# A quantised feed-forward kernel with a rebuilt head: weights laid out on the host, mixing blocks gathered by rows, vectors spread by matmul

### What does this kernel compute?

```python
y = jnp.einsum('bct,bcd->bdt', x, weights[token])          # x: 64 x 32 x 512
h = y.reshape(-1, 512).astype(bfloat16)
def quant(v, inv):                                         # per row
    vs = v.astype(float32) * inv
    s = maximum(max(abs(vs), -1) / 127, 1e-8)
    return clip(round(vs / s), -127, 127), s
qg, sg = quant(h, inv_gate);  qu, su = quant(h, inv_up)
gate = (qg @ w_gate.T) * sg * s_wgate                      # w_gate, w_up: 256 x 512
up   = (qu @ w_up.T) * su * s_wup
mid  = clip(silu(gate) * up, -10, 10).astype(bfloat16)
qi, si = quant(mid, inv_inter)
out = x + ((qi @ w_down.T) * si * s_wdown).reshape(x.shape) # w_down: 512 x 256
```

### What does the change do?

- The host lays the three weights out with the contraction on the partitions, and TensorE reads their upper halves in place; the transposes of weights and the copies of them are gone.
- The host lays out, for each token and each of the four places in a tile, the 32 rows of the block-diagonal matrix, zeros included. The first four tiles (before three) gather 128 such rows of 512 bytes each by an indirect DMA on GpSimd.
- Six vectors come as one row; TensorE spreads five of them with a column of ones, and ScalarE or VectorE copies them out.
- The checks of the weights stand in VectorE's first rounds, and there are three maxima.
- The scales of a tile's input and those of the middle of the tile three before are taken in one pair of operations, behind the product of gate and up. Tile 0 goes in two halves.
- The orders on ScalarE and TensorE differ; there are 44 warm-up products, before 52.

```diff
@@ SyncE
-            sp.dma_start(token_row[:, :], token.unsqueeze(0)).then_inc(row_in, 16)
+            sp.dma_start(places[:, :], token_table).then_inc(places_in, 16)
             load(0)
             load(1)
-            sp.wait_ge(row_in, 16)
-            sp.wait_ge(mix_zero, 1)
-            for t in range(2):
-                for j in range(PER // 2):
-                    early_block(t, j)
+            load_weight(0, w_gate)
+            load_weight(1, w_up)
             load(2)
-            for j in range(PER):
-                early_block(2, j)
-            for vector, dst in ((s_gate, s_in[:, 0, :]), (s_up, s_in[:, 1, :])):
-                sp.dma_start(dst, vector.partition_broadcast(P)).then_inc(scales_in, 16)
+            sp.dma_start(inv_mid[:, :], vectors[:, 2 * T + 2 * I:2 * T + 3 * I].to_broadcast([P, I])).then_inc(mid_in, 16)
             sp.wait_ge(picked_in, 16)
             sp.dma_start(picked_dram, picked[:, :]).then_inc(picked_out, 16)
             load(3)
-            sp.dma_start(raw[0][:, 2, :].rearrange("p (b k) -> p b k", k=I),
-                         w_down.rearrange("(b p) k -> p b k", p=P)).then_inc(w_in[2], 16)
+            load_weight(2, w_down)
             sp.wait_ge(picked_out, 16)
...
-            sp.dma_start(inv_mid[:, :], inv_inter.partition_broadcast(P)).then_inc(mid_in, 16)
-            sp.dma_start(s_out[:, :], s_down.partition_broadcast(P)).then_inc(s_out_in, 16)
@@ GpSimd
+            def pick_rows(t):
+                pool.indirect_dma_start(mix_all[:, t, :], None, mix_rows,
+                                        bass.IndirectOffsetOnAxis(ap=rows_of[:, t:t + 1].bitcast(mybir.dt.uint32), axis=0)
+                                        ).then_inc(early_in[t], 16)
-            pool.dma_start(tokens[:, :], token.unsqueeze(1)).then_inc(token_in, 16)
-            load_weight(0, w_gate)
-            diagonal(0, ident_bf16)
-            load_weight(1, w_up)
+            pool.wait_ge(rows_done, 1)
+            pick_rows(0)
+            pick_rows(1)
             pool.wait_ge(token_in, 16)
             pool.indirect_dma_start(picked[:, :], None, mix_w,
...
+            pick_rows(2)
+            pick_rows(3)
@@ ScalarE
+            act.dma_start(vector_row[:, :], vectors).then_inc(vectors_in, 16)
+            act.dma_start(tokens[:, :], token.unsqueeze(1)).then_inc(token_in, 16)
             act.preload_act_table(ACT.Silu)
...
             for i in range(TILES + 6):
                 if exists(i - 6):
                     qm_out(i - 6)
+                if exists(i):
+                    y_out(i)
                 if exists(i - 2):
                     quantise(i - 2)
...
-                if exists(i):
-                    y_out(i)
@@ VectorE
+            def scales(slot):
+                first, last = (0 if exists(slot) else 2), (3 if exists(slot - LAG) else 2)
+                if exists(slot):
+                    dve.wait_ge(amax_done, slot + 2)
+                if exists(slot - LAG):
+                    dve.wait_ge(amaxm_done, slot - LAG + 1)
+                nc.vector.tensor_scalar(scale[:, slot, first:last], amax[:, slot, first:last], 1.0 / QMAX, LEAST_SCALE,
                                         ALU.mult, ALU.max).then_inc(scale_done, 1)
+                dve.wait_ge(scale_done, scaled(slot))
+                nc.vector.reciprocal(rscale[:, slot, first:last], scale[:, slot, first:last]).then_inc(rscale_done, 1)
...
+            def rest_in(m):
+                dve.wait_ge(w_in[m], 16)
+                nc.vector.tensor_reduce(rest_most[:, m:m + 1], low_bits(raw[0][:, m, :]), AX.X, ALU.max).then_inc(rest_done, 1)
...
             amax_in(1)
-            scale_in(1)
-            weight_out(1)
+            scales(1)
+            rest_in(0)
             for i in range(2, TILES + 6):
...
                 if exists(i - 3):
                     amax_mid(i - 3)
-                if exists(i):
-                    scale_in(i)
-                if exists(i - 3):
-                    scale_mid(i - 3)
                 if exists(i - 2):
                     intermediate(i - 2)
+                if i < TILES + LAG:
+                    scales(i)
+                if exists(i - 2):
                     clip(i - 2)
-                if i == TILES:
-                    rest_in_gate_up()
-                if i == TILES + 1:
-                    rest_in_down()
-                if i == TILES + 3:
+                if i in (2, 3):
+                    rest_in(i - 1)
+                if i == TILES + 4:
                     raise_flag()
@@ TensorE
+            def spread_row(n, first, last):
+                nc.tensor.matmul(spread[n], one_row[:, :], vector_row[:, first:last],
+                                 start=True, stop=True).then_inc(spread_done, 1)
+            def half_of_products(p, m, parts):
+                for j in range(parts):
                     for c in range(TC):
+                        last = nc.tensor.matmul(gu_ps[p][:, m, :], q_t[p][:, m, c, :],
+                                                bf16_top(raw[j][:, m, c * I:(c + 1) * I]),
+                                                start=(j == 0 and c == 0), stop=(j == parts - 1 and c == TC - 1))
...
             keep_warm(WARM_UP)
+            pe.wait_ge(one_done, 2)
+            pe.wait_ge(vectors_in, 16)
+            spread_row(0, 0, T)
+            spread_row(1, T, 2 * T)
             mix_in_batch(0)
             mix_in_batch(1)
-            weight(0)
-            mix_in_batch(2)
-            weight(1)
-            transpose_q(0)
-            weight(2)
-            for i in range(3, TILES + 6):
+            spread_row(2, 2 * T, 2 * T + 2 * I)
+            spread_row(3, 2 * T + 3 * I, 3 * T + 3 * I)
+            for i in range(2, TILES + 6):
+                if exists(i):
+                    mix_in_batch(i)
                 if exists(i - 3):
                     gate_up(i - 3)
-                if exists(i):
-                    mix_in_batch(i)
+                if exists(i - 6):
+                    down(i - 6)
                 if exists(i - 2):
                     transpose_q(i - 2)
-                if exists(i - 6):
-                    down(i - 6)
                 if exists(i - 5):
                     transpose_mid(i - 5)
```

More of the change, by code:

```diff
@@ L14, with adaln_ffn @@
 ROUND_TO_F16 = float(3 * 2 ** 22 + OFFSET_BITS)
-def adaln_ffn(nc, x, token, mix_w, w_gate, s_gate, w_up, s_up, w_down, s_down, inv_gate, inv_up, inv_inter, out):
+def adaln_ffn(nc, x, token_table, token, mix_rows, mix_w, w_gate, w_up, w_down, vectors, out):
     B, C, T = x.shape
     S = mix_w.shape[0]
-    I = w_gate.shape[0]
+    I = w_gate.shape[1] * P // T
     PER = P // C
@@ L24, in adaln_ffn @@
     TC, IC = T // P, I // P
-    EARLY = 3
-    WARM_UP = 52
+    EARLY = 4
+    WARM_UP = 44
     RES = 4
     AHEAD = 4
+    LAG = 3
     x_rows = x.rearrange("b c t -> (b c) t")
@@ L57, in adaln_ffn @@
         raw = [sb(f"raw{j}", [P, 3, 1024], F32) for j in range(PARTS)]
-        w_t = [sb(f"w_t{j}", [P, 3, 1024], BF16) for j in range(PARTS)]
         ones = sb("ones", [P, 1], F32)
-        rest = sb("rest", [P, 1024], F32)
-        rest_sums = sb("rest_sums", [P, 2], F32)
+        rest_most = sb("rest_most", [P, 3], F32)
         flag = sb("flag", [1, 1], F32)
@@ L65, in adaln_ffn @@
         x_sb = sb("x_sb", [P, TILES * T], F32)
[L66 to L70, removed]
+        amax = sb("amax", [P, TILES + LAG, 3], F32)
+        scale = sb("scale", [P, TILES + LAG, 3], F32)
+        rscale = sb("rscale", [P, TILES + LAG, 3], F32)
         y_bf = [sb(f"y_bf{p}", [P, T], BF16) for p in range(2)]
@@ L129, in exists, with scaled @@
             return 0 <= t < TILES
+        def scaled(slot):
+            return slot + 2
         block = ctx.enter_context(nc.Block())
@@ L223, in residual @@
                                         ALU.add).then_inc(res_done, 1)
-            pool.dma_start(tokens[:, :], token.unsqueeze(1)).then_inc(token_in, 16)
-            load_weight(0, w_gate)
-            diagonal(0, ident_bf16)
-            load_weight(1, w_up)
+            nc.gpsimd.memset(ident_f16[:, :], 0.0).then_inc(ident_zero, 1)
+            pool.wait_ge(ident_zero, 1)
+            pool.affine_select(out=ident_f16[:, :], in_=ident_f16[:, :], compare_op=ALU.not_equal, fill=1.0,
+                               base=0, pattern=[[-1, P]], channel_multiplier=1).then_inc(ident_done, 1)
+            pool.wait_ge(rows_done, 1)
+            pick_rows(0)
+            pick_rows(1)
             pool.wait_ge(token_in, 16)
-            pool.indirect_dma_start(picked[:, :], None, mix_w.rearrange("s c d -> s (c d)"),
+            pool.indirect_dma_start(picked[:, :], None, mix_w,
                                     bass.IndirectOffsetOnAxis(ap=tokens[:, 0:1].bitcast(mybir.dt.uint32), axis=0)
                                     ).then_inc(picked_in, 16)
[L233 to L238, removed]
-                if exists(i):
-                    smooth(i)
+            pick_rows(2)
+            pick_rows(3)
```

(141 more changed lines are left out.)

175 lines of the change are left out of this document (64 added, 111 removed).

### What does the profiler show before the change?

How to read it: one execution, slowest core, us unless ns; L and a number is a source line. 1 busy time by engine, 2 the same in 40 slices (tenths; PEclk the granted TensorE clock), 3 DMA queues, 4 the chain that set the end, 5 groups by cost and what they waited for, 6 DMA issues and landing times.

```text
span 96.2 us, 1583 instructions
## 1 busy us (share of the span) xinstructions
PE 58.1 (60%) x425; PEld 36.7 (38%) x430; DVE 72.2 (75%) x174; ACT 63.0 (66%) x113; POOL 67.6 (70%) x57
## 2 busy tenths in 40 slices
PE   0694694594259478595675957759584674307700
PEld 0694332363126436354353643436343442102100
DVE  5300039749855899999999999999999999995360
ACT  5000044859468998989899898988989877323100
POOL 5504077626437859999999999999999656737710
PEclk9999759999999999999999999999999999655555
DMA  1999759947932411253361542202302023021433
GB/s 35 202 278 391 204 104 249 262 83 135 348 88 83 112 38 74 84 141 115 106 218 51 167 119 102 109 24 85 116 0 109 5 107 112 0 109 57 161 111 114
DMA packets 8796, 12.05 MB, mean 125 GB/s; under 512 B 3026, under 2 KB 3922, under 8 KB 8786
## 3 DMA queue, kind: packets, MB, share of 16 engines
q1 hardware_dynamic: 7906, 10.08, 33.9%
q0 software_dynamic: 400, 1.31, 3.8%
q10 hardware_dynamic: 480, 0.54, 3.2%
HBM read 7.47 MB, written 4.46 MB: 124 GB/s over the span
## 4 chain that ended last, share of the span: by engine, by line
DVE 53%; DMA 15%; issue 13%; PE 7%; SPq 3%; ACT 2%; POOL 2%; POOLq 0%; ACTq 0%
DVE y_ps L359 13%; DVE ffn L406 12%; DVE gu L373 9%; DMA x_sb<-in_x 7%; DVE gu_ps L378 6%; DMA picked<-in_L_cond_weights,tokens 5%; DVE amax_m L390 4%; DMA picked_dram<-picked 4%; PE o_ps L610 3%; PE gu_ps L582 2%; ACT q_t L269 2%; DVE rscale L367 2%; SPq L173 2%; POOL raw L195 1%; DVE rest L414 1%
## 5 line engine op out<-in xcount | busy, mean ns | idle before, releaser
L206 POOL TENSOR_TENSOR xs<-y_bf,inv_in 128x1024 f32<-128x1024 bf16 x15 | 32.1, 2143 | 9.2 <-ACT y_bf L255 8.7
L582 PE MATMUL gu_ps<-w_t,q_t 128*128 128x256 bf16 x128 | 16.7, 274 | 17.3 <-ACT q_t L269 17.3
L262 ACT ACTIVATE q<-xs,rscale 128x512 f32<-128x512 f32 x32 | 21.4, 724 | 1.8 <-DVE rscale L367 1.7
L222 POOL TENSOR_TENSOR res<-ffn,x_sb 128x512 f32<-128x512 f32 x15 | 19.1, 1270 | 2.7 <-DVE ffn L406 2.7
L560 PE MATMUL y_ps<-x_sb,mix_all 128*128 128x512 f32 x32 | 17.7, 643 | 5.1 <-DMA mix_all<-in_L_cond_weights 2.0
L359 DVE TENSOR_REDUCE y_ps<-xs 128x2 f32<-128x1024 f32 x16 | 19.5, 1219 | 1.1 <-POOL xs L204 1.1
L582 PEld LDWEIGHTS gu_ps<-w_t,q_t 128*128 128x128 bf16 x128 | 11.3, 98 | 21.0 <-ACT q_t L269 19.9
L255 ACT ACTIVATE y_bf<-y_ps 128x512 bf16<-128x512 f32 x16 | 9.3, 581 | 12.5 <-PE y_ps L560 12.5
L269 ACT ACTIVATE q_t<-qt_ps 128x1024 bf16<-128x1024 f16 x16 | 16.2, 1014 | 0.3 <-PE qt_ps L566 0.3
L373 DVE TENSOR_TENSOR gu<-gu_ps,s_in 128x512 f32<-128x512 f32 x16 | 10.9, 683 | 4.6 <-PE gu_ps L582 4.6
L215 POOL TENSOR_TENSOR xm<-clipped,inv_mid 128x256 f32<-128x256 bf16 x16 | 11.7, 734 | 3.6 <-DVE clipped L385 3.6
(11 more groups left out here) (40 smaller groups left out, 56.3 us busy)
## 6 DMA issues: line engine op xcount, KB each, us to landing
x_sb<-in_x SPq DMA_DIRECT2D x16, 256.0 KB, 3.4
out<-res SPq DMA_DIRECT2D x16, 256.0 KB, 2.0
raw<-in_L_ffn_w_gate POOLq DMA_DIRECT2D x1, 512.0 KB
raw<-in_L_ffn_w_up POOLq DMA_DIRECT2D x1, 512.0 KB
raw<-in_L_ffn_w_down SPq DMA_DIRECT2D x1, 512.0 KB, 4.7
inv_in<-in_L_ffn_inv_gate ACTq DMA_DIRECT2D x1, 256.0 KB, 4.2
inv_in<-in_L_ffn_inv_up ACTq DMA_DIRECT2D x1, 256.0 KB, 6.1
picked_dram<-picked SPq DMA_DIRECT2D x1, 256.0 KB, 3.4
```

Of the source, the lines that this page charges most:

```text
L206: nc.gpsimd.tensor_tensor(xs[t % 2][:, :, :], y_bf[t % 2][:, :].unsqueeze(1).to_broadcast([P, 2, T]), inv_in[:, :, :], ALU.mult).then_inc( ...
L222: nc.gpsimd.tensor_tensor(res[t % RES][:, :], ffn[t % 2][:, :], x_sb[:, t * T:(t + 1) * T], ALU.add).then_inc(res_done, 1)
L262: nc.scalar.activation(q[t % 2][:, m, :], xs[t % 2][:, m, :], ACT.Copy, bias=ROUND_TO_F16, scale=rscale[:, t, m:m + 1]).then_inc(q_done, 1)
L582: last = nc.tensor.matmul(gu_ps[p][:, m, :], q_t[p][:, m, c, :], w_t[j][:, m, c * I:(c + 1) * I], start=(j == 0 and c == 0), stop=(j == pa ...
```

### How fast was the old version?

| | before |
|---|---|
| time, median of 3 runs | 98.12 us (97.98 to 102.44) |
| the profiled execution: time, span | 97.98 us, 96.2 us |
| PE, DVE, ACT, POOL busy | 58.1, 72.2, 63.0, 67.6 us |
| DVE busy from 48 to 60 us (of 12) | 11.69 us |
| POOL busy from 48 to 60 us (of 12) | 11.82 us |
| DVE, POOL busy from 84 to 96 us (of 12) | 6.03, 4.46 us |

### What happened to the run time?

New time over old: 1.0521, so slower.

| | before | after |
|---|---|---|
| time, median of 12 runs each | 99.05 us (97.54 to 102.44) | 105.87 us (102.33 to 108.54) |
| ratio to before | 1 | 1.0521 (95% interval 1.0427 to 1.0615): slower |
| the profiled execution: time, span | 97.98 us, 96.2 us | 106.98 us, 105.2 us |
| PE, DVE, ACT, POOL busy | 58.1, 72.2, 63.0, 67.6 us | 69.0, 78.7, 65.5, 68.8 us |
| smoothing of tile 4 starts | 27.94 us | 30.17 us |

The ratio compares undisturbed runs only, while the profiled execution of the changed kernel was one of its longer ones; so the 9.0 us between the two spans are more than the 5.2%.

What follows compares the result with a forecast made beforehand. The prediction took GpSimd to bound the steady stretch at 4.08 us a tile, so gains came only from the ends: 98.1 - 4.3 (head) - 2.0 (tail) = 91.8 us, range 89.2 to 95.2 us.

Steps and rivals of the forecast that it cites:

- Merging the two scale chains shortens VectorE alone; I count nothing for it.: Steady stretch: the merge relieves only VectorE and leaves GpSimd's three operations and their order unchanged, so no gain was counted.
- GpSimd bounds the steady stretch at 4.08 us.: Steady stretch: GpSimd's smoothing 2.14, middle scaling 0.67 and residual 1.27 us make each tile's 4.08 us, without a gap.
- Tile 4's load binds the head, and lands 4.3 us sooner.: Head: the regular cycle starts behind x tile 4's load; an earlier matrix gather lands it 4 to 5 us sooner, counted 4.3.
- The two checks of 2.43 us at the end are worth 2.0 us.: Tail: two checks leave VectorE's chain; the second partly covers a wait for GpSimd, so 2.0 of 2.43 us count.
- The strongest way to the other side: Steady cycles: new order of scales and quantising opens 0.5 us in each of 16 (8 us), about 99.8 us; slower 0.03.
- the gain at the two ends: Head and tail: the whole forecast gain, 4.3 us from tile 4 landing sooner and 2.0 us from checks leaving the end.

### Why was the prediction wrong?

**The main cause.** The change made the kernel slower because it moved the two row maxima of the input from PSUM to SBUF and merged them with that of the middle, so that the operation that turns them into scales has three columns. With source and destination both in SBUF, that VectorE operation does not get on while GpSimd's smoothing (a tile times the two smoothing vectors, 2.14 us) runs: it took 1.14 us in place of 0.15, and ended within 0.03 us of the smoothing's end in the cycles read. VectorE was almost full, so each tile took 4.69 us in place of 4.07. With that operation issued one column at a time, and nothing else different, the changed kernel took 96.55 us in place of 105.87 (ratios to the kernel before 0.9813 and 1.0521), at 3.97 us a tile. And the kernel before, with its two maxima put to SBUF and nothing else different, took 118.64 us, 22% more. With the changed kernel's maxima put back to PSUM, the three-column operation took 0.15 us beside a smoothing; that kernel was no faster (107.63 us), because the edit brought a new wait of the mix for the scales, 4.79 us around.

The Trainium skill states the mechanism: "SBUF — State Buffer", section "Who interferes with whom", has it that VectorE's `tensor_scalar` can enter a mode that takes the port pair shared with GpSimd, and that the later comer then blocks fully. "VectorE: DVE Perf Modes", section "What auto-detection actually checks", has among the conditions of such a mode that the single source and the destination lie in SBUF. The traces agree: 1.89 us from SBUF, 0.15 us from PSUM, beside the same smoothing.

**The second cause.** In the profiled execution the head came 2.2 us later where 4.3 us sooner was forecast. Two spread products (which copy a vector to all partitions) stood between the second and the third mix, at the lower of TensorE's two clocks, and ScalarE's fixed order put the copy of the third mix ahead of quantising tile 0, which so began at 20.45 us in place of 15.86. With all four spreads moved to where TensorE waits for the gathered rows, and nothing else different, tile 0 was quantised at 15.21 us, and the kernel took 101.01 us (1.0363 times the kernel before, 1.0521 without the move; the intervals overlap). With the one-column scales in both, the move took the kernel from 96.55 to 91.5 us (0.9813 and 0.9412, intervals apart). How much of this is the place of the spreads and how much the clock stays open: with the maxima put back to PSUM and the spreads left in their old place, the two products took 2.2 us in place of 3.8, and tile 0 was quantised at 17.07 us.

Point by point:

- *"Merging the two scale chains shortens VectorE alone; I count nothing for it."* This step failed, and it is the one that turned the result. It put the merged operation at nothing without pricing it for its new source: the operation before reads `y_ps`, in PSUM, the merged one `amax`, in SBUF. The eleven middle tiles of the profiled execution took 6.4 us more, and 5.7 us of that went when the operation was issued one column at a time.
- *GpSimd bounds the steady stretch at 4.08 us.* Near in size, but not the mechanism: the chain of waits of the kernel before runs through VectorE alone from 34 to 72 us, at 4.07 us a tile. The three records of GpSimd overlap a little: with the one-column scales, once VectorE was no longer held up, GpSimd ran without a gap at 3.97 us a tile.
- *Tile 4's load binds the head, and lands 4.3 us sooner.* The wait for tile 4 did go, though its load was issued only 2.5 us sooner (17.06 us, before 19.54), and the head with the spreads first and one-column scales is 4.0 us ahead of the kernel before. A step failed here too, the one that let the path end at that load: what follows in TensorE's and ScalarE's queues ahead of tile 0's quantising was not added up, and the spreads were not priced at all.
- *The two checks of 2.43 us at the end are worth 2.0 us.* In the changed kernel the tail was 24.5 us, before 24.1: nothing. There one more scale operation of 1.14 us waits for the last smoothing, and TensorE's granted clock is 0.50 from 84 to 90 us, where the gate and up products of one tile took 1.89 us in place of 1.08. With one-column scales and spreads first the tail was 20.9 us, 3.2 us shorter. With the one-column scales alone it was 22.3 us. How much of the rest is the checks and how much the clock was not tried.
- *The strongest way to the other side* was a gap of 0.5 us in each cycle from the new order. The size was near (0.62 us), the reason was not: with the one-column scales the late cycles of the new order are shorter (3.97 us), so the gap came from the operand's place. That the size was near is luck.

With both faults taken out the kernel takes 91.5 us where 91.8 was forecast. The agreement is in part luck: the head gave -4.0 us of the span for the forecast -4.3, but by another path, the tail -3.2 for -2.0, and the eleven tiles between +0.3 for nothing, as their first cycles were longer than before (up to 4.46 us). So the gain at the two ends had been there; effects that the sum left out took it back.

### What carries over to other kernels?

When a change moves an operand from PSUM to SBUF, price the operation anew if GpSimd is busy beside it: a tiny VectorE operation can last as long as a long one of GpSimd, and here issuing it by single columns took the wait away. A small operation whose mean time jumps, and whose end falls on the end of another engine's operation, is the sign to look for in a timeline. In a pipeline's head, write down each in-order queue up to the first tile's slowest step: an independent product put between two mixes delays all that stands behind it, and here the free place was in the wait just ahead of the first mix.

### What was not expected of the hardware?

- In these runs the wait depends on the width. From SBUF to SBUF, the scale operation waited with two columns (1.89 us, in the kernel before with its maxima put to SBUF) and with three (1.14 us, in the changed kernel); with one column it did not, in 46 operations of 0.14 to 0.15 us, many of them beside a running smoothing.
- TensorE was busy for 10.61 of the 12 us from 12 to 24 us of the changed kernel, with float32 spreads and mixes for the most part, and its granted clock stayed at 0.50 (1.2 GHz). It had fallen between 8 and 10 us, when TensorE stood idle from 7.61 to 10.45, and was back at 1.00 from 26 us on. With the spreads moved ahead, and nothing else different, the clock was 0.92 over the same stretch; there too it fell, to 0.50 from 8 to 12 us, but while TensorE was busy without a break, and it was back at 1.00 from 14 us on. So the idle time alone does not account for the fall, and what made the clock stay low was not tried by itself.
